# Graph-network kernel: source rows for four groups at once, counts evicted in pairs from even columns, all seven root blocks beside the groups

### What does this kernel compute?

```python
# x: 1250 nodes x 768; 40000 edges sorted by dst; 3 edge types, 3 node types
def rgcn_conv(h, src, dst, edge_type, w_rel, w_root, bias):
    xw = jnp.einsum('nd,rde->rne', h, w_rel)
    msg = xw[edge_type, src]
    onehot = jax.nn.one_hot(edge_type, NUM_REL, dtype=h.dtype)
    count = jax.ops.segment_sum(onehot, dst, num_segments=num_nodes)
    inv = jnp.where(count > 0, 1.0 / jnp.maximum(count, 1.0), 0.0)
    msg = msg * inv[dst, edge_type][:, None]
    agg = jax.ops.segment_sum(msg, dst, num_segments=num_nodes)
    return agg + h @ w_root + bias
h = jnp.maximum(_layernorm(x, axis=-1), 0.0)
h = jnp.concatenate([h, node_emb[node_type]], axis=-1)      # 896 wide
h = relu(rgcn_conv(h, ..., w_rel1, w_root1, b1))            # 896 wide
h = relu(rgcn_conv(h, ..., w_rel2, w_root2, b2))            # 768 wide
h = relu(rgcn_conv(h, ..., w_rel3, w_root3, b3))
return x + h
```

### What does the change do?

- A batch of source products now covers four groups. Its two matmuls (one per half of 125 edges) are 512 columns each and fill the two banks of `pair`; before, a batch was two matmuls of 256 columns in one bank, and the two banks alternated. The codes that feed them are laid out anew: ten transfers of codes instead of three.
- The counts of two groups lie in two banks of a set and are evicted by one ScalarE instruction; the sets alternate.
- A window starts at the lowest destination rounded down to an even column.
- All seven root blocks (399 steps instead of 342) are spread over the groups. Their chunks alternate between two banks; before, they had three.
- The second half of the source rows takes the place of the second buffer of raw root weights, so those have one buffer in this stage. The next weights wait for the end of the counting.
- VectorE makes the destination rows of group g + 4 ahead of the addition of group g - 2; before, the addition of group g stood ahead of them.

```diff
-BATCH = 2
+BATCH = 4
-BESIDE = (T[0] - 1) * ROOT_STEPS
+EMB_LEAD = 6
+BESIDE = T[0] * ROOT_STEPS
...
             for a in range(PLACED):
-                n = min(PLACES, GP - a * PLACES)
-                sp.dma_start(codes[a][0:CODES * n, :], feats[a * PLACES:a * PLACES + n, :, :]).then_inc(codes_in, 16)
+                for u in range(SUBS):
+                    sp.dma_start(codes[a][u * CODES * PLACES:(u + 1) * CODES * PLACES, :],
+                                 feats[a * PLACES:(a + 1) * PLACES, :, u].rearrange("p f h i -> p f (h i)")).then_inc(codes_in, 16)
...
+                if 1 <= q < ROW_TILES:
+                    sp.wait_ge(raw_used, q)
...
-            def source_rows(b, which):
+            def source_rows(b):
                 act.wait_ge(src_ready, b + 1)
-                act.wait_ge(group_counted, BATCH * b - RING + BATCH + RING_CREDIT)
-                nc.scalar.activation(ring_src[0:SUB, which].rearrange("p u s c -> p u (s c)"), batch_bank(which), ACT.Relu
+                if b >= 2:
+                    act.wait_ge(group_counted, BATCH * (b - 1) + RING_CREDIT)
+                nc.scalar.activation(ring_src[b % 2][0:SUB].rearrange("p u s c -> p u (s c)"), pair[0:SUB], ACT.Relu
                                      ).then_inc(src_hot, 1)
-            def evict(g):
-                act.wait_ge(group_counted, g + RING_CREDIT + 1)
-                act.wait_ge(group_added, g + TMP_CREDIT - TMP + 1)
-                nc.scalar.activation(win_tmp[g % TMP], trio[:, 1, g % 2, 0:WIN_COLS], ACT.Copy).then_inc(group_evicted, 1)
+            def evict(q):
+                act.wait_ge(group_counted, 2 * q + 2 + RING_CREDIT)
+                act.wait_ge(group_added, 2 * q + 2 - TMP + TMP_CREDIT)
+                nc.scalar.activation(win_tmp[q % 2], pair_banks(q), ACT.Copy).then_inc(pair_evicted, 1)
...
+            V.tensor_scalar(lowest_i, lowest_i, EVEN, None, ALU.bitwise_and)
...
-                    add_group(g, slot, firsts[slot])
-                    if g + RING < GROUPS:
-                        hot_rows(g + RING, slot)
...
+            for g in range(GROUPS + 2):
+                if g + RING < GROUPS:
+                    hot_rows(g + RING, g % RING)
+                added = g - 2
+                if added >= 0:
+                    if added % RING == 0:
+                        firsts = first_of(added, RING)
+                    add_group(added, firsts[added % RING])
+                beside_rows(g)
...
             for g in range(GROUPS):
                 pe.wait_ge(main_hot, g + 1)
                 pe.wait_ge(src_hot, g // BATCH + 1)
-                pe.wait_ge(group_evicted, g + BANK_CREDIT - 1)
-                count(g % RING, g % 2).then_inc(group_counted, 1)
-                if g % BATCH == 0 and g // BATCH + 2 < BATCHES:
-                    source_products(g // BATCH + 2)
+                if g % 2 == 0:
+                    pe.wait_ge(pair_evicted, g // 2 - 1 + BANK_CREDIT)
+                count(g % RING, ring_src[g // BATCH % 2], g % BATCH).then_inc(group_counted, 1)
+                if g % BATCH == 0 and g // BATCH + 1 < BATCHES:
+                    source_products(g // BATCH + 1)
                 for step in steps_beside(g):
                     root_step(step)
-            for step in range(BESIDE, T[0] * ROOT_STEPS):
-                root_step(step)
```

More of the change, by code:

```diff
@@ L42 @@
 GP = GROUPS // HALVES
+PAIRS = GROUPS // 2
 HE = EDGES // GP
 WIN = 12
+EVEN = 2046
 WIN_COLS = NODE_TILES * RELS * WIN
@@ L49 @@
 RING = 4
-BATCH = 2
+BATCH = 4
 BATCHES = GROUPS // BATCH
 CODES = 4
-PLACES = P // CODES
+PLACES = P // CODES // SUBS
 PLACED = (GP + PLACES - 1) // PLACES
@@ L307, in gnn_kernel @@
         extra = flat_a[0:GP, 10 * HE + 4:10 * HE + 4 + HALVES]
+        lowest_i = flat_a[0:GP, 10 * HE + 6:10 * HE + 6 + HALVES].bitcast(I32)
         RAW = 4 * MATS * P
@@ L349, in gnn_kernel @@
         WINS = 2 * FEATS + NODE_TILES * P
-        win_tmp = [flat_hb[:, WINS + s * WIN_COLS:WINS + (s + 1) * WIN_COLS] for s in range(TMP // 2)]
-        win_tmp += [win_more[:, s, :] for s in range(TMP // 2)]
+        win_tmp = [flat_hb[:, WINS:WINS + TMP // 2 * WIN_COLS].rearrange("p (s c) -> p s c", s=TMP // 2), win_more[:]]
         type_n = flat_hb[:, WINS + TMP // 2 * WIN_COLS:WINS + TMP // 2 * WIN_COLS + 2 * NODE_TILES].bitcast(I32)
@@ L379, in gnn_kernel @@
         ring_main = flat_ih[:, 0:RING * SUBS * WIN_COLS].rearrange("p (s u c) -> p s u c", s=RING, u=SUBS)
-        ring_src = flat_ih[:, RING * SUBS * WIN_COLS:RING * SUBS * (WIN_COLS + P)].rearrange(
-            "p (b u s c) -> p b u s c", b=RING // BATCH, u=SUBS, s=BATCH)
+        ring_src = [a.rearrange("p (u s c) -> p u s c", u=SUBS, s=BATCH) for a in (
+            flat_ih[:, RING * SUBS * WIN_COLS:RING * SUBS * (WIN_COLS + P)],
+            raw0[1].bitcast(F16)[:, 0:BATCH * SUBS * P])]
         used = RING * SUBS * (WIN_COLS + P) // 2
@@ L396, in gnn_kernel, with edge_order @@
         assert used <= RELS * N
[L399 to L403, removed]
+        SET = HALVES * SUB
+        codes = [late[:, NODE_TILES * IN_CH + a * SET // 2:NODE_TILES * IN_CH + (a + 1) * SET // 2].bitcast(F16)
+                 for a in range(PLACED - 1)] + [spare[:, 0:SET]]
+        feats = flat_a[0:GP, 12 * HE:14 * HE].bitcast(F16).rearrange("p (f u h i) -> p f u h i", f=CODES, u=SUBS, h=HALVES)
+        feats_in = feats.rearrange("p f u h i -> p f h u i")
+        low_squares = key_tmp.bitcast(F16)[:, 0:HE].rearrange("p (u h i) -> p u h i", u=SUBS, h=HALVES)
+        def edge_order(a):
+            return a.rearrange("p (h u i) -> p h u i", h=HALVES, u=SUBS)
         digit_hi, digit_lo = rows_of(11).bitcast(I32), rows_of(14).bitcast(I32)
@@ L411, in gnn_kernel, with pair_banks, root_bank @@
         trio = ctx.enter_context(nc.psum_tensor("trio", [P, 2, 3, BANK], F32))
+        def pair_banks(q):
+            return trio[:, q % 2, 0:2, 0:WIN_COLS]
+        def root_bank(t, c):
+            return trio[:, (len(CHUNKS) * t + c) % 2, 2]
         def emb_bank(o):
-            return (trio[:, 1, 2] if o < T[0] else pair[:, o % 2])[0:EMB_COLS, 0:P]
+            return (root_bank(o, 1) if o < T[0] else pair[:, o % 2])[0:EMB_COLS, 0:P]
         def unit_bank(u):
@@ L445, in end_pieces, with batch_rows @@
             return pieces
-        def batch_rows(b):
+        def batch_rows(b, u):
             half, p = b * BATCH // GP, b * BATCH % GP
[L450 to L456, removed]
+            first = u * P // SUBS + p % PLACES // PATTERN_SUBS * LO_ROW
+            place = p % PATTERN_SUBS
+            part_codes = codes[p // PLACES][first:first + LO_ROW, half * SUB:(half + 1) * SUB]
+            return part_codes, pattern[first:first + LO_ROW, place * P:(place + BATCH) * P]
         edges_in, x_first_in, x_mid_in, x_in, small_in = sem("edges_in"), sem("x_first_in"), sem("x_mid_in"), sem("x_in"), sem("small_in")
@@ L495, in own_view, with buffer_of @@
             return ks, w_raw_b if first and half else w_raw[:, 0:ks * MATS * P]
+        def buffer_of(q):
+            return 0 if q < ROW_TILES else q % 2
         def fill_count(q):
-            return 16 * (q // 2 + 1)
+            return 16 * len([n for n in range(q + 1) if buffer_of(n) == buffer_of(q)])
         block = ctx.enter_context(nc.Block())
@@ L566, in _ @@
                 fill_block(own_fill(0, t), RELS, t)
+            sp.wait_ge(counts_done, 1)
             for r in range(RELS):
@@ L643, in _ @@
             pool.memset(one, 1.0).then_inc(consts_made, 1)
[L644 removed]
+            pool.memset(feats[:, 3].rearrange("p u h i -> p (u h i)"), 1.0).then_inc(coded, 1)
             def join(n):
@@ L698, in _ @@
             act.wait_ge(digits_made, 1)
[L699 to L702, removed]
+            nc.scalar.activation(feats_in[:, 0], edge_order(digit_hi), ACT.Copy)
+            nc.scalar.activation(feats_in[:, 1], edge_order(digit_lo), ACT.Copy)
+            nc.scalar.activation(feats_in[:, 2], edge_order(digit_hi), ACT.Square)
+            nc.scalar.activation(low_squares.rearrange("p u h i -> p h u i"), edge_order(digit_lo), ACT.Square).then_inc(squared, 1)
             for a in range(4):
@@ L713, in high_w0 @@
                 act.wait_ge(w0_scaled, o // T[0] + 1)
-                act.wait_ge(raw_in[q % 2], fill_count(q))
+                act.wait_ge(raw_in[buffer_of(q)], fill_count(q))
                 if 2 <= o < T[0] + 2:
@@ L787, in _ @@
             act.wait_ge(rows_kept, 1)
-            source_rows(0, 0)
+            source_rows(0)
             high_w0(0, own_fill(0, 0))
@@ L792, in _, with beside_group @@
             act.wait_ge(max_over_all, 1)
-            for g in range(GROUPS):
+            def beside_group(g):
                 if g in NODE_AT:
@@ L797, in _ @@
                     high_w0(1, own_fill(0, 1))
-                for t in range(T[0] - 1):
-                    if g == group_of(t * ROOT_STEPS) + 1:
+                for t in range(T[0]):
+                    if g == group_of(t * ROOT_STEPS + EMB_LEAD) + 1:
```

(92 more changed lines are left out.)

22 lines of the change are left out of this document (10 added, 12 removed).

### What does the profiler show before the change?

One profiled execution on the slowest core, in us unless ns is written; L12 is line 12 of the kernel. 1 busy time (PEld: TensorE's weight loads), 2 busy tenths in 40 slices (PEclk: granted clock), 3 DMA queues, 4 the chain that ended last, 5 costly groups with the idle time before them and its releaser, 6 DMA issues.

```text
span 1537.0 us, 24474 instructions
## 1 busy us (share of the span) xinstructions
PE 1495.5 (97%) x8678; PEld 849.8 (55%) x8678; DVE 762.4 (50%) x1476; ACT 375.5 (24%) x630; POOL 19.0 (1%) x60
## 2 busy tenths in 40 slices
PE   4799999999999999999999999999999999999998
PEld 3344455555555555565656565656565555656564
DVE  9988845467356638824242424242524333333333
ACT  8688841110110112220202020202021111111110
POOL 3000000000000000000000000000000000000000
PEclk9899999999999999999999999999999999999999
DMA  7000002241234122111111111111201102020100
GB/s 235 25 13 25 13 13 74 78 119 53 85 100 120 49 62 70 36 48 41 49 41 48 41 48 41 48 41 48 58 16 43 48 28 74 0 74 2 45 17 17
DMA packets 97663, 80.18 MB, mean 52 GB/s; under 512 B 5094, under 2 KB 86068, under 8 KB 97600
## 3 DMA queue, kind: packets, MB, share of 16 engines
q1 hardware_dynamic: 89888, 75.50, 16.4%
q10 hardware_dynamic: 7712, 3.84, 0.9%
HBM read 74.99 MB, written 3.84 MB: 51 GB/s over the span
## 4 chain that ended last, share of the span: by engine, by line
PE 95%; DVE 3%; issue 1%; ACT 1%; DVEq 0%; ACTq 0%
PE pair L1728 25%; PE trio L1754 24%; PE trio L1596 13%; PE trio L1672 12%; PE trio L1746 8%; PE trio L1620 4%; PE trio L1565 3%; PE pair L1575 2%; PE trio L1662 1%; PE trio L1602 1%; PE trio L1766 1%; DVE h_a L1035 1%; DVE tile_max L1132 0%; PE trio L1814 0%; DVE counts L1177 0%
## 5 line engine op out<-in xcount | busy, mean ns | idle before, releaser
L1754 PE MATMUL trio<-counts,late 128*128 (+2 forms) x2100 | 371.9, 339 | 0.0
L1754 PEld LDWEIGHTS trio<-counts,late 128*128 (+2 forms) x2100 | 205.3, 98 | 164.3
L1249 DVE SCALAR_TENSOR_TENSOR late<-pair,sc,late 128x384 f16<-128x384 f32 x120 | 74.1, 618 | 292.1 <-ACT late L875 290.0
L1728 PE MATMUL pair<-w_split,h_b 128*128 128x384 f16 (+1 forms) x1260 | 205.7, 326 | 0.0
L1596 PE MATMUL trio<-h_a,w_split 128*128 128x416 f16 x1134 | 204.4, 339 | 0.0
L1672 PE MATMUL trio<-counts,h_b 128*128 128x416 f16 (+3 forms) x1080 | 190.8, 339 | 0.0
L875 ACT ACTIVATE late<-pair,sc 128x384 f16<-128x384 f32 x120 | 69.8, 581 | 448.4 <-PE pair L1728 448.4
L1728 PE MATMUL pair<-w_split,h_a 128*128 128x384 f16 (+1 forms) x1080 | 176.5, 326 | 0.0
L1728 PEld LDWEIGHTS pair<-w_split,h_b 128*128 (+2 forms) x1260 | 126.6, 100 | 78.5
L1415 DVE SCALAR_TENSOR_TENSOR part<-trio,sc,inv 128x416 f32<-128x416 f32 (+1 forms) x105 | 68.4, 652 | 199.1 <-PE trio L1754 196.7
L1596 PEld LDWEIGHTS trio<-h_a,w_split 128*128 128x128 f16 x1134 | 109.4, 97 | 87.3
(11 more groups left out here) (202 smaller groups left out, 1087.8 us busy)
## 6 DMA issues: line engine op xcount, KB each, us to landing
w_split<-in_L_gnn_w_rel_dram SPq DMA_DIRECT2D x42, 448.0 KB, 4.1
late<-in_L_gnn_w_rel_dram SPq DMA_DIRECT2D x36, 256.0 KB, 3.3
w_split<-in_L_gnn_w_rel_dram SPq DMA_DIRECT2D x21, 384.0 KB, 3.0
late<-in_L_gnn_w_rel_dram SPq DMA_DIRECT2D x18, 384.0 KB, 3.2
late<-in_L_gnn_w_rel_dram SPq DMA_DIRECT2D x18, 192.0 KB, 2.8
h_b<-in_x_dram SPq DMA_DIRECT2D x6, 576.0 KB
w_split<-in_L_gnn_w_root_dram SPq DMA_DIRECT2D x7, 448.0 KB, 3.9
late<-in_L_gnn_w_root_dram SPq DMA_DIRECT2D x12, 256.0 KB, 4.5
```

The lines of the kernel that those rows point to most:

```text
L1249: V.scalar_tensor_tensor(out=lo, in0=pair[0:rows, bank, 0:RELS * P], scalar=c_(l, M_SCALE)[0:rows], in1=hi, op0=ALU.mult, op1=ALU.subtract ...
L1728: last = M.matmul(pair[0:rows, bank, 0:RELS * P], h_in[l][:, ph, k, bass.ds(j * P, rows)], w_split[:, k, pw, 0:RELS, :].rearrange("p m e - ...
L1754: last = M.matmul(trio[:, slot, c, 0:cw], msgs[pm][0:rows, bass.ds(j, 1), r * P:(r + 1) * P].rearrange("p j e -> p (j e)"), counts[0:rows, ...
```

### What were the times without the change?

| what | us |
|---|---|
| time, median of 3 runs (lowest to highest) | 1539.21 (1539.15 to 1539.84) |
| the profiled execution | 1538.71 |
| its span in the trace | 1537.0 |
| TensorE busy over the span | 1495.5 (97%) |
| VectorE busy over the span | 762.4 (50%) |
| ScalarE busy over the span | 375.5 (24%) |
| from 120 to 160 us: TensorE, VectorE, ScalarE busy | 38.61, 35.88, 33.09 of 40 |

### What happened to the run time?

Faster: a run takes 0.98% less time than it did.

The kernel went from 1539.31 us to 1524.61 us (medians of four runs each; after, 1523.07 to 1524.68), a ratio of 0.9902 with a 95% interval of 0.9889 to 0.9914: 14.7 us faster. The profiled execution took 1524.68 us, its span is 1523.0 us. Three of the four runs after took 1524.6 us and one took 1523.07 us, and what that one did otherwise is not recorded.

What follows compares the result with a forecast made beforehand. TensorE was taken to bound the stage: 147 us of work plus 4 us of waits, 151 us, then about 2 us before the degrees and perhaps 0.5 us later start; degrees near 205 instead of 217.17 us, hence 1526.5 us, range 1518 to 1535.

Steps and rivals of the forecast that it cites:

- A batch costs 0.58 us, by columns (28.8 us become 23): TensorE's source products in the counting stage: 40 double-width batches at 0.58 us, 23 us in all against 28.8 us.
- Of about 13 us of waits some 4 us stay: Counting stage: of some 13 us TensorE waits for VectorE and ScalarE, about 4 us stay, making 151 us.
- The helpers get lighter: Counting stage: all additions take 0.34 us, none 0.42 us; ScalarE evicts and prepares source rows half as often.
- The 57 left-over root steps still cost TensorE their 10 us, now beside the groups: Root products on TensorE: all 399 steps take 72 us within the stage; 10 us of leftover steps followed it before.
- About 2 us of idle time before the degrees: End of the counting stage: the last pair's eviction and additions, no longer hidden behind leftover steps, cost about 2 us.
- Ten transfers delay the start by 0.5 us: Start of the counting stage: more small transfers of codes may delay it by 0.5 us.
- The rival of the prediction: Counting stage: TensorE waits for ScalarE's longer instructions each batch, 1.05 us per group, 1543 us; chance of slower 0.07.

### Why was the prediction right, and where its sum was not?

The forecast of 1526.5 us (1518 to 1535) held: 1524.61 us. The direction, the size and the place (all ahead of the degrees, nothing behind them) were right. Its terms were not, and that it came within 2 us is luck: TensorE's work up to the degrees was 136.6 us instead of 147 us (-10.4), the time beside that work was 9.8 us instead of 4 us (+5.8), the start came 0.8 us later than forecast, and the degrees, which nobody expected to change, took 1.8 us longer. Together that is -2.0 us, and 1526.5 us became 1524.6 us.

**The main cause.** The source products on TensorE take half the time, and the rest of the change lets the stage use that. A source product is a small matmul that makes the one-hot source rows of some groups of edges; a batch is two of them, 32 partitions deep, between matmuls of full depth. Before, two of 256 columns took 0.36 us for two groups; after, two of 512 columns take 0.36 us for four, because the two halves lie on different partitions and run side by side. That is 80 x 0.36 = 28.8 us down to 14.4 us, and the gain is 14.7 us. With everything else of the change but the source products of before, the kernel took 1537.7 us, 1.6 us of gain. With both halves put on the same partitions again and all else kept, a batch took 0.58 us and the kernel 1531.9 us: running side by side is worth 8.8 us of TensorE's work and 7.3 us of time, half of the gain. The other 5.6 us of the 14.4 us, 40 x 0.14 us, come by an estimate from half as many places where shallow matmuls interrupt deep ones: one product standing alone between deep ones takes 0.35 us, though its 512 columns would be 0.22 us by the pace of the root steps. That part rests on these distances; the kernel with the two products set apart, which was to time it, took 1553.0 us, but half of its loss was waits, with ScalarE standing still 53 us for source products instead of 13 us.

**But the source products alone make the kernel slower.** Put alone into the kernel before, they gave 1544.4 us, 5.1 us more than before: TensorE got its 14.4 us back, and the time beside its work rose from 14.6 to 33.4 us. Its waits for VectorE's destination rows grew from 4.2 to 31.6 us as listed. These rows stand behind additions, the additions behind ScalarE's evictions, and the evictions behind source rows that ScalarE now makes in one instruction of 1.02 us instead of two of 0.59 us; that this instruction starts the chain is argued from the waits and was not run by itself. With the rest of the change, above all two sets of two banks for the counts and VectorE's new order (rows four groups ahead, additions two groups behind), the time beside the work is 9.8 us. The order is needed, not a gain by itself: undone alone in the changed kernel it cost 18.0 us, put alone into the kernel before it gave 1540.2 us. What the two sets of banks give was not measured: no kernel had the new source products and the new order without them.

The steps of the prediction, the failed ones first:

- *A batch costs 0.58 us, by columns (28.8 us become 23).* Mis-sized, the largest error: it is 0.36 us, 14.4 us in all. The step overlooked that the diff gives each half its own partitions, which was there to read. 0.58 us is exactly what the batch takes without that. The Trainium skill's page "TensorEngine Tiling (Array Packing)" says in its section "Key Properties" that different tiles can execute matmuls in parallel and that a change of tiling mode drains TensorE. This trace agrees with the first: one product is listed with 0.42 us, two together with 0.43 us, and with 0.64 us when both lie on the same partitions. It fits the second, though no row shows a drain as such: the weight loads sit idle 0.29 us before the products and 0.23 us after them.
- *Of about 13 us of waits some 4 us stay.* By the distances 14.6 us became 9.8 us, of which about 1.9 and 2.6 us are the lower clock at the start of the stage and the rest, 12.7 and 7.2 us, waits. This error took back 5.8 us of what the first one had left out.
- *The helpers get lighter.* True in the rows and worth nothing. From even columns an addition takes a median of 0.346 us instead of 0.423 us, and with odd starts again the kernel took 1525.2 us, 0.6 us more. One eviction for two saves ScalarE about 0.19 us each time, and with two instructions again the kernel took 1522.5 us, 2.2 us less. In these two cases less work for a helper brought nothing that TensorE waited for.
- *The 57 left-over root steps still cost TensorE their 10 us, now beside the groups.* This held in the time: with that block behind the groups again the kernel took 1524.7 us, the same. Beside the groups the block does fill gaps, and the last root step ends 3.8 us sooner; the idle time behind it (2.0 us) and the slow degrees (1.8 us) take that back.
- *About 2 us of idle time before the degrees.* Right: 2.01 us. Not foreseen: the granted clock falls to its lower level (0.51 from 203 to 205 us) behind it, and the degrees take 7.13 us instead of 5.29 us.
- *Ten transfers delay the start by 0.5 us.* The start came 1.3 us later, and not through the transfers: with three transfers the counts began at 53.1 us, against 52.9 us with ten and 51.6 us before. VectorE's preparation of the keys, with more steps in a row, had already grown by about 0.9 us when its copy of the biases began (12.84 us instead of 11.91 us); where the other 0.4 us come from stays open.

The rival of the prediction, a pace set by ScalarE's longer instructions with 1543 us, was a sound one in its time. Two partial changes ended there, 1544.4 us with the source products alone and 1542.7 us with VectorE's old order, but in both TensorE's longest waits were for VectorE's destination rows (31.6 and 29.8 us).

### What carries over to other kernels?

When a shallow matmul comes in pairs, put the two on different partitions (here they also wrote to different banks, as they did in the kernel with both on the same partitions): two then cost what one costs, 0.36 us, and each place where they interrupt deep matmuls has a price of its own, about 0.14 us here. When TensorE gets shorter in a stage that it shares with helpers, check first what stands ahead of the next thing that TensorE needs from a helper, and how many groups ahead the helper works; without that room the saving turns into waits, here about 18.8 us of them for 14.4 us saved. Undo the parts of a combined change one by one and also try them alone: here neither of the two parts tried alone gave a gain, and three that were undone alone (one eviction instruction for two groups, even columns, the seventh block beside the groups) had brought nothing.

### What was not expected of the hardware?

- The granted clock after a short idle time is not decided by its length alone. Behind 2.01 us of idle time the degrees took 7.13 us with the clock at its lower level (0.51 of full speed from 203 to 205 us) in the changed kernel, and 5.44 us at full clock behind 2.01 us as well with the source products of before; with VectorE's old order they took 5.45 us behind 2.01 us. With 1.8 us and evictions in two instructions they took 5.45 us. The transfers of weights in that stretch do not decide it either: 391 GB/s went with a clock of 0.51 from 203 to 205 us in the changed kernel, 356 GB/s with 1.00 from 218.5 to 220.5 us with the source products of before. What does stays open.
- An addition of two f16 tensors in rows of 12 columns took a median of 0.346 us when every window began at an even column, and 0.423 us (0.330 to 0.493 us) when windows began at any column. All 160 of the latter fall into two groups, 72 with a median of 0.341 us and 88 with a median of 0.467 us; that the slower ones are those from odd columns is concluded from the kernel with even starts, where none took more than 0.384 us. The Trainium skill's page "VectorE: DVE Perf Modes", section "Mode 2×_1P — pack two bf16 into one 32-bit read", asks for 4-byte alignment for two results per cycle; the direction agrees, but 0.467 us over 0.341 us is a factor of 1.37 and not of two.
